# Convolution taps read from PSUM, a mixer step in a new order, and accumulators zeroed step by step

### Which function is being tuned?

```python
# x: (4, 2048, 512); mod = silu(c) @ wmod gives sa, ca, ga, sb, cb, gb
h = layernorm(x) * (1 + ca) + sa
x = x + ga * mixer(h)
h = layernorm(x) * (1 + cb) + sb
x = x + gb * moe(h)

# mixer, in chunks of 128 tokens
xn = h * rsqrt(mean(h * h) + eps) * norm_w
z, xBC, dt = split(xn @ in_proj_w.T)          # 1024, 1280, 16 columns
conv = sum(pad[:, k:k + l, :] * conv_w[:, k] for k in range(4)) + conv_b   # pad: xBC, 3 rows ahead
xs, B, C = split(conv * sigmoid(conv))
dt = softplus(dt + dt_bias)
L = exp(segsum(dt * A))                        # per head, lower triangle
y = (C B^T * L) (xs * dt) + (C state) * exp(cumsum(dt * A)) + D * xs
state = decay * state + B^T (xs * dt * decay_to_end)
y = rmsnorm(y * silu(z)) * gnorm_w
mixer = y @ out_proj_w.T

# moe: sigmoid scores, 4 of 8 groups, 8 of 64 experts for each token,
# expert = (silu(x Wg) * (x Wu)) Wd, weighted sum, plus one shared expert
```

### What was edited?

The projection's matmuls now take three more columns, kept of the chunk before in `xn_t` instead of in `raw`; their result stays in PSUM, the copies to `raw` are gone, and ScalarE's first tap and VectorE's three others read PSUM. The mask product `gm` is written back into PSUM. `gz` has two buffers. The order on TensorE, VectorE, ScalarE and GpSimd is new in many places. The accumulators are zeroed by 128 rows in each mixer step, from the queue of SyncE. (The removed lines are those of the function above.)

```diff
 # setup
-                    for dram in acc_dram:
-                        act.dma_start(dram.rearrange("(p n) d -> p n d", p=P), zeros...).then_inc(s_zero, 16)
 # SyncE, each step, ahead of the weight loads
+                        for dram in acc_dram:
+                            sp.dma_start(rows_of(dram, ws), zeros[:, 0:DM]).then_inc(s_zero, 16)
+        def group(g):
+            return range(3 * g, min(3 * g + 3, NE))
+        def raw_of(i):
+            return half((1, 0, 6, 7)[i // 3])[:, i % 3 * (OLD + P):(i % 3 + 1) * (OLD + P)]
 # GpSimd: the list scatter (q) goes ahead of r2 (c)
 # ScalarE
+                    if f is not None:
+                        act.wait_ge(S["xnT_ps"], f + 1)
+                        act.wait_ge(S["carry"], f + 1)
+                        nc.scalar.copy(xn_t[:, :, OLD:], half(0).rearrange("p (k t) -> p k t", k=KD)).then_inc(S["xnT_sb"], 1)
 ... exps, btok, then the two exps of lm, then hn2
-                    def projections(g):
-                        nc.scalar.copy(raw[:, 1 - p, 4 * g:4 * g + n, TAPS - 1:], ...).then_inc(S["raw_sb"], 1)
-                            last = nc.scalar.activation(acc[:, i, :], raw[:, 1 - p, i, 0:P], ACT.Identity,
+                            last = nc.scalar.activation(acc[:, i, :], raw_of(i)[:, 0:P], ACT.Identity,
                                                         bias=conv_b[:, i:i + 1], scale=conv_w[:, i, 0:1])
 ... xr, both tanh of z, the copy of y_t, then the square of y
 # TensorE: small products (c), transposes of xr (f), rows (c), then
+                        for g in range(XGROUPS):
+                            if g == 2 and c is not None:
+                                pe.wait_ge(S["l_exp"], 2 * c + 1)
+                            if g == 3 and t is not None:
+                                transposes()
+                            for i in group(g):
+                                for k in range(KD):
+                                    last = nc.tensor.matmul(raw_of(i), w_in[:, k, m:m + P], xn_t[:, k, :], ...)
 ... router (t), then ydiag (c) with its 16 heads, then the state product:
-                        pe.wait_ge(S["l_exp"], 2 * c + 1)
+                            pe.wait_ge(S["taps"], XGROUPS * (f + 1))
+                            pe.wait_ge(S["dt_raw"], f + 1)
                         at_least(pe, S["state_done"], c)
                         ... bank[3] <- xbc, state
 ... new states, then z, transposes of y, rank
+                    if f is not None:
+                        pe.wait_ge(S["xbc_done"], f + 1)
+                        ... transposes of xbc to bank[1], until now the first work of the next step
 ... output projection
 # VectorE: carry, then (c) small products, x1s, lm products; (e) stats; then the split of part 0 (was first)
-                tt(gm[:], half(4)[:, 0:P], tri[:], ALU.mult)
+                tt(half(4)[:, 0:P], half(4)[:, 0:P], tri[:], ALU.mult)
-                                        last = stt(out=acc[:, i, :], in0=raw[:, 1 - p, i, k:k + P], scalar=conv_w[:, i, k:k + 1],
+                                        last = stt(out=acc[:, i, :], in0=raw_of(i)[:, k:k + P], scalar=conv_w[:, i, k:k + 1],
                                                    in1=acc[:, i, :], op0=ALU.mult, op1=ALU.add)
 # VectorE: routing (t) goes ahead of the sum for y (c); state's sum goes behind y's first two sums
```

More of the change, by code:

```diff
@@ L162, in mixer @@
         ends = sb("ends", [P, NCH])
-        raw = sb("raw", [P, 2, NE, TAPS - 1 + P])
+        xn_t = sb("xn_t", [P, KD, TAPS - 1 + P])
         state = sb("state", [P, DI])
@@ L231, in _ @@
                     nc.gpsimd.memset(ones_bf[:], 1.0).then_inc(s_const, 1)
-                    nc.gpsimd.memset(raw[:], 0.0).then_inc(s_const, 1)
+                    nc.gpsimd.memset(xn_t[:], 0.0).then_inc(s_const, 1)
                     nc.gpsimd.memset(minus_half[:], -0.5).then_inc(s_const, 1)
@@ L338, in mixer @@
         RT = 3 * P
+        XGROUPS = 4
+        OLD = TAPS - 1
         passed = sem("passed")
@@ L425, in mixer @@
         names = ("ln1_stat hn_done h_half h_done ssq_done rr_done xr_done xg_half xg_done "
-                 "xnT_ps xnT_sb xbc_ps raw_sb carry tap0 conv_done conv_th xbc_done dt_raw dt_abs dt_u dt_done "
+                 "xnT_ps xnT_sb xbc_ps carry tap0 taps conv_th xbc_done dt_raw dt_abs dt_u dt_done "
                  "z_ps z_th gz_done xtok_ps xt_sb small_ps small_sb exps btok_sb etk_done rows_ps l_in "
@@ L538, in _ @@
                     sp.wait_ge(w_st[i], 32 * NSET)
-                sp.wait_ge(s_zero, 16 * (1 + NACC))
+                sp.wait_ge(s_zero, 16 * (1 + NACC * NSET))
             @block.gpsimd
@@ L590, in step @@
                         nc.gpsimd.tensor_tensor(rr[:], rre[:], minus_half[:], ALU.pow).then_inc(S["rr_done"], 1)
+                    if q is not None:
+                        wait_apart(pool, S["pos_done"], q + 1, passed)
+                        for k in range(TOPK):
+                            pool.indirect_dma_start(
+                                list_dram, bass.IndirectOffsetOnAxis(ap=pos[:, p, k:k + 1], axis=0),
+                                tok_id[:, p:p + 1], None).then_inc(list_st[p], 16)
                     if c is not None:
@@ L640, in step @@
                         nc.scalar.activation(btok[:], half(4)[:, P:2 * P], ACT.Copy, scale=col(ends, c)).then_inc(S["btok_sb"], 1)
[L641 to L644, removed]
+                    if c is not None:
+                        for j in range(2):
+                            act.wait_ge(S["rows_ps"], 2 * c + j + 1)
+                            nc.scalar.activation(lm[:, j * DI:(j + 1) * DI], (bank[3] if j == 0 else bank[1])[:], ACT.Exp).then_inc(S["l_exp"], 1)
                     if t is not None:
@@ L648, in step @@
                         nc.scalar.activation(hn2[:], x1[:, 1 - p, :], ACT.Identity, bias=nm2[:], scale=rs2[:]).then_inc(S["hn2_done"], 1)
[L649 to L652, removed]
-                    def projections(g):
[L655 to L658, removed]
                     def first_tap(g):
-                        act.wait_ge(S["raw_sb"], 3 * f + g + 1)
+                        act.wait_ge(S["xbc_ps"], XGROUPS * f + g + 1)
                         at_least(act, S["xbc_done"], f)
-                        for i in range(4 * g, min(4 * g + 4, NE)):
-                            last = nc.scalar.activation(acc[:, i, :], raw[:, 1 - p, i, 0:P], ACT.Identity,
+                        for i in group(g):
+                            last = nc.scalar.activation(acc[:, i, :], raw_of(i)[:, 0:P], ACT.Identity,
                                                         bias=conv_b[:, i:i + 1], scale=conv_w[:, i, 0:1])
@@ L687, in step @@
                         first_tap(2)
+                    if f is not None:
+                        first_tap(3)
                     if t is not None:
@@ L701, in step @@
                     if f is not None:
-                        act.wait_ge(S["conv_done"], f + 1)
+                        act.wait_ge(S["taps"], XGROUPS * (f + 1))
                         at_least(act, S["yoff_ps"], f - 1)
@@ L708, in step @@
                         nc.scalar.activation(xr[:], h[:], ACT.Copy, scale=rr[:]).then_inc(S["xr_done"], 1)
+                    if f is not None:
+                        act.wait_ge(S["z_ps"], 2 * f + 1)
+                        at_least(act, S["y_done"], f - 1)
+                        nc.scalar.activation(gz[:, 1 - p, 0:512], half(0), ACT.Tanh, scale=0.5).then_inc(S["z_th"], 1)
+                    if f is not None:
+                        act.wait_ge(S["z_ps"], 2 * f + 2)
+                        nc.scalar.activation(gz[:, 1 - p, 512:1024], half(1), ACT.Tanh, scale=0.5).then_inc(S["z_th"], 1)
+                    if c is not None:
+                        act.wait_ge(S["yT_ps"], c + 1)
+                        at_least(act, S["out_ps"], c)
+                        nc.scalar.copy(y_t[:].rearrange("p k t -> p (k t)"), bank[2][:]).then_inc(S["yT_sb"], 1)
                     if c is not None:
@@ L730, in step @@
                     if c is not None:
[L732 to L737, removed]
                         at_least(pe, S["yT_sb"], c)
@@ L744, in step @@
                         nc.tensor.matmul(half(4)[:, 2 * P + NH:2 * P + 2 * NH], ones[:], dta[:], start=True, stop=True).then_inc(S["small_ps"], 1)
+                    if f is not None:
+                        pe.wait_ge(S["xr_done"], f + 1)
+                        at_least(pe, S["gz_done"], 2 * f - 1)
+                        for k in range(KD):
+                            last = nc.tensor.transpose(half(0)[:, k * P:(k + 1) * P], xr[:, k * P:(k + 1) * P], ident[:])
+                        last.then_inc(S["xnT_ps"], 1)
+                    if c is not None:
                         at_least(pe, S["x1_done"], c)
+                        at_least(pe, S["rank_done"], c - 1)
                         for j in range(2):
@@ L755, in step, with transposes @@
```

(139 more changed lines are left out.)

39 lines of the change are left out of this document (6 added, 33 removed).

### What did one profiled run look like?

How to read it: one execution, slowest core, us unless ns; L and a number is a source line. 1 busy time by engine, 2 the same in 40 slices (tenths; PEclk the granted TensorE clock), 3 DMA queues, 4 the chain that set the end, 5 groups by cost and what they waited for, 6 DMA issues and landing times. The chain is left out here.

```text
span 6411.1 us, 109995 instructions
## 1 busy us (share of the span) xinstructions
PE 5781.9 (90%) x28797; PEld 4345.1 (68%) x28798; DVE 3957.1 (62%) x10033; ACT 2733.7 (43%) x5780; POOL 3763.9 (59%) x2980
## 2 busy tenths in 40 slices
PE   2888888888888888888859999999999999999899
PEld 0556555565565565565548888888788888888787
DVE  1888888888888888888834444444344444444355
ACT  1555555555555555555513333333333333333322
POOL 0466666666666666666645555555555555555477
PEclk8899999999999999999979999999999999999999
DMA  9243343333343333333348887887877777887687
GB/s 351 107 124 119 106 131 120 111 130 107 117 136 105 119 125 105 122 122 105 129 123 194 196 217 173 213 196 175 228 155 176 186 164 179 211 214 196 106 269 256
DMA packets 338146, 1028.39 MB, mean 160 GB/s; under 512 B 55060, under 2 KB 59412, under 8 KB 337124
## 3 DMA queue, kind: packets, MB, share of 16 engines
q1 hardware_dynamic: 175512, 669.44, 30.3%
q0 software_dynamic: 145568, 321.56, 25.7%
q10 hardware_dynamic: 16816, 34.37, 1.4%
HBM read 580.45 MB, written 444.74 MB: 160 GB/s over the span
## 5 line engine op out<-in xcount | busy, mean ns | idle before, releaser
L1324 POOL DMA_INDIRECT acc_dram<-y_e,ids x576 | 907.9, 1576 | 1115.6 <-ACT y_e L1397 680.3
L1205 PE MATMUL bank<-w_hi,x_hi 128*128 (+1 forms) x2560 | 1058.0, 413 | 0.0
L1205 PE MATMUL bank<-w_hi,x_lo 128*128 (+1 forms) x2560 | 1002.3, 392 | 0.0
L1205 PE MATMUL bank<-w_lo,x_hi 128*128 (+1 forms) x2560 | 1001.5, 391 | 0.0
L938 DVE SCALAR_TENSOR_TENSOR acc<-raw,conv_w,acc 128x128 f32<-128x128 f32 x1920 | 820.3, 498 | 7.3 <-ACT acc L665 7.3
L602 POOL DMA_INDIRECT list_dram<-tok_id,pos x512 | 633.3, 1237 | 155.9 <-issue 154.6
L1415 DVE TENSOR_TENSOR h_lo<-bank,h_hi 128x256 fp32r<-128x256 f32 x576 | 243.5, 423 | 753.5 <-ACT h_hi L1386 746.8
L1397 ACT ACTIVATE y_e<-bank,xg_e 128x512 f32<-128x512 f32 x576 | 396.4, 688 | 693.4 <-PE bank L1205 649.1
L1316 POOL DMA_INDIRECT xg_e<-h_dram,ids x576 | 572.0, 993 | 195.0 <-issue 174.1
L1391 ACT ACTIVATE th_f<-bank 128x256 f32<-128x256 f32 x576 | 221.3, 384 | 1017.6 <-PE bank L1205 964.1
L770 PE MATMUL bank<-xn_t,w_in 128*128 128x128 f32 x5120 | 590.5, 277 | 66.4 <-ACT xn_t L644 66.4
(11 more groups left out here) (248 smaller groups left out, 10997.2 us busy)
## 6 DMA issues: line engine op xcount, KB each, us to landing
hi_dram<-w_hi_m SPq DMA_DIRECT2D x130, 768.0 KB, 7.4
lo_dram<-w_raw SPq DMA_DIRECT2D x130, 768.0 KB, 8.8
w_hi<-hi_dram SPq DMA_DIRECT2D x130, 768.0 KB
w_lo<-lo_dram SPq DMA_DIRECT2D x130, 768.0 KB
w_raw<-in_w_experts_dram SPq DMA_DIRECT2D x128, 768.0 KB
acc_dram<-zeros ACTq DMA_DIRECT2D x2, 16640.0 KB, 102.5
acc_c<-acc_dram SPq DMA_DIRECT2D x128, 256.0 KB, 3.5
h_dram<-h SPq DMA_DIRECT2D x64, 288.0 KB
```

What stands on the lines that cost most here:

```text
L1205: last = nc.tensor.matmul(acc, a, b, start=(i == 0), stop=(i == len(terms) - 1))
L1324: pool.indirect_dma_start(acc_dram[r % NACC], bass.IndirectOffsetOnAxis(ap=ids[:, r:r + 1], axis=0), y[:, r % YSLOTS, :], None, compute_op ...
```

### What were the times without the change?

| what | value |
|---|---|
| time, median of 3 runs | 6409.36 us (6405.9 to 6409.71) |
| profiled execution | 6412.97 us, span 6411.1 us, mean granted TensorE clock 0.951 |
| busy share of the span | TensorE 90%, weight loads 68%, VectorE 62%, GpSimd 59%, ScalarE 43% |
| first data of the mixer on VectorE | at 143.45 us |
| first expert scatter | at 3316.4 us |
| one mixer step, from one cumulative-sum matmul (line 743) at 1999.83 us to the next at 2047.61 us | 47.78 us |
| accumulators zeroed in the setup | 2 transfers of 16640 KB |

### What did the forecast say?

The prediction took a loop between TensorE and VectorE to bound the mixer step, with TensorE's 41.8 us as floor. 6409 - 180 (mixer) - 40 (setup) = 6189 us; it predicted 6190 us, between 6070 and 6330.

### Faster or slower?

Faster: a run takes 6.5% less time than it did.

The changed kernel takes 5990.34 us (median of 4 runs, 5987.81 to 5992.14) against 6409.47 us: a ratio of 0.9347, with a 95% interval of 0.9331 to 0.9363, or 419 us less.

What follows compares the result with a forecast made beforehand.

Steps and rivals of the forecast that it cites:

- the slow taps: VectorE in the mixer: 18 of 30 taps at 0.51 us each, read as VectorE sharing SBUF with GpSimd.
- the size of the mixer's gain: Mixer step: from 47.78 us to 44.9 us, 2.8 us less, times 64 is 180 us.
- the floor: TensorE's matmuls in a mixer step, about 41.8 us, taken as the least a step can take.
- 3.5 for the taps: VectorE's taps in a mixer step: with the raw operand in PSUM, 0.31 us for all 30, 3.5 us less.
- 1.3 for the mask products: VectorE's two mask products in a mixer step, 1.86 us each, may give 1.3 us.
- the 12 taps taken as the unhindered ones: VectorE in the mixer: 12 taps took 3.74 us, 0.31 each, the duration expected for all 30 from PSUM.
- a third saving: Mixer order: weight split leaves the mask products' lead-up, routing precedes y, TensorE work fills the wait for y; not sized separately.
- a stall: TensorE in the mixer: the state product waits for all taps, the gate projection behind it; not sized in the main forecast.
- The setup: Ahead of the mixer: accumulators' 34 MB are about 88 us at 385 GB/s; 40 us counted, as the modulation's chain remains.
- the zeros cost nothing in the mixer: Zeroing the accumulators in the mixer steps, where the DMA share is 0.36, adds no time.
- The rival: Mixer: taps stay at 0.5 us, TensorE's new wait adds 2 us a step, giving 6497 us; chance of slower 0.06.

### Why was the prediction right on the direction and wrong on the size?

The forecast was 6190 us, between 6070 and 6330; the kernel took 5990.34 us, 419 us less than before and 80 us under the range.

**The main cause** of the measured gain is that VectorE's taps no longer read two operands in SBUF while GpSimd works there: with the taps' first operand alone taken from SBUF again (a tile of zeros), and everything else as changed, the kernel took 6331.87 us, which gives back 342 us of the 419 us. In the step looked at, the stretch of the taps themselves is only 1.3 us longer (9.6 against 8.3 us); 3.8 us are the routing behind them (8.2 against 4.4 us), which then met GpSimd's work, put off until the taps were done. The forecast had named this meeting of VectorE and GpSimd as its reading of the slow taps, and it holds, though not as a slower rate of 0.51 us for 18 of 30 taps: before the change 26 of 30 took 0.34 us, as in PSUM, and four took 0.86 to 1.99 us, each until a product of GpSimd ended. The Trainium skill has it on the page "SBUF — State Buffer", section "SBUF: two separate sides": VectorE with two SBUF inputs and GpSimd contend for a shared pair of ports that one of them holds for its whole instruction while the other blocks. The trace agrees: a tap of the old kernel took 1.99 us and ended 0.15 us after the GpSimd product beside it, and one GpSimd product took 6.71 us beside SBUF taps and 1.27 us beside PSUM taps.

**The step that failed** is the size of the mixer's gain: "TensorE's 41.8 us is the floor; I put the step at 44.9 us, 2.8 us less, times 64 is 180 us." The mean step fell from 47.11 to 41.38 us, 5.7 us, or 361 us over the 63 steps between the first and the last chunk's statistics. The forecast took its 2.8 us all from TensorE's idle time and none from its work. The idle time fell by 4.1 us a step (5.9 to 1.8), and the work by 1.6 us (41.2 to 39.6, in mean steps; the forecast's 41.8 us are of one longer step). Two things were missed.

- The forecast itself counted 4.8 us less on VectorE (3.5 for the taps, 1.3 for the mask products) and then cut this to 2.8, out of regard for TensorE. VectorE worked 4.9 us less in each step (40.9 to 36.0 us): the taps gave 4.9 (12.8 to 7.9) and the mask products 1.3, and other operations on it grew. The taps were sized at 3.5 because the 12 taps taken as the unhindered ones, 0.31 us each, had one of 0.86 us among them. The step followed this chain. With one of VectorE's three taps left out in the old order, VectorE worked 2.4 us less and the step fell by 2.3.
- The floor was no floor. The output projection within it took 9.48 us because it began at a granted clock of 0.50, after 6 us in which TensorE worked 1.37 us. Without that wait it took 7.03 us after the change. Three extra matmuls in the wait of the old kernel brought the granted clock over 1,200 us from 0.93 to 0.99, an entry of the projection from 756 to 597 ns and the kernel from 6408 to 6349 us, with more work done. The page "TensorE: Matmul & The Clock Gate" of the Trainium skill, section "What's actually happening", says that "activity releases the throttle", and the run with extra matmuls agrees. Standing still is not all of it here: in 8 of 28 steps of the changed kernel the clock still fell to 0.50, in the one looked at after TensorE had worked 4.28 of 4.5 us, at the end on products of 16 and 64 columns. The projection's lowered clock was worth only 59 us in the old order: VectorE's wait for it fell by 2.0 us a step, but VectorE's work grew by 0.8.

**The new order** was forecast as a third saving, and also as a stall, since the state product waits for all taps. No wait of TensorE for the taps shows in the changed kernel ahead of that product, and routing fills VectorE's own wait: with routing put back behind y, VectorE stood 1.8 us a step for the state product (0.56 us in most steps, 3.9 us in those where TensorE's clock was low) and the kernel took 6137.56 us, 147 us more. But the order and the mask products without PSUM taps are worth little: 6331.87 us, with the taps' operand in SBUF, is only 22 us under 6411.3 - 57.2 us, the kernel before less what the zeros' place gives. The order makes the PSUM taps pay; alone it pays next to nothing.

**The setup** was forecast at 40 us. With the zeros alone put back there the kernel took 6047.54 us, so they were worth 57 us. The direction and the reason held (the DMA engines full at 385 GB/s before, a share of 0.59 after), and the size was too small by 17 us. Some 40 us did come from the wait for the modulation's weights (the second half of its matmuls began at 56.30 instead of 96.16 us); left out was that the store and reload of the modulation rows and the first input, behind it, also got shorter, by 16 us of VectorE's wait (31.66 to 15.63 us). That the zeros cost nothing in the mixer was right: 41.38 us a step with them and 41.39 without.

**The rival**, taps that stay at 0.5 us and a wait of TensorE that adds 2 us a step, did not come about: a tap's mean fell from 498 to 339 ns, and no wait for the taps shows on TensorE.

What stays open: PSUM taps in the old order were not tried, nor were the mask products alone, whose 1.3 us a step are read from rows only. How much the clock that still falls after the change costs is not shown either.

### What carries over to other kernels?

Where VectorE and GpSimd both work on SBUF, look at the longest duration of an operation beside its median, and not at its mean: taps of 339 ns with some of 1987 ns among them were held up one by one. Moving one operand to PSUM can then free both engines, with more gained behind the operation than in it. Do not take a busy engine's time as a floor before its granted clock is read for each stretch. And when a buffer's new place makes one result late, find work for the engine that waits for it: here this was 147 us of the gain.

### What did the runs show of the hardware that was not expected?

- VectorE operations with both tensors in SBUF were not slowed evenly beside GpSimd: of 762 taps in 1,200 us, 661 took under 0.35 us, and the other 101 took 0.7 to 2.0 us and ended 0.15 us after a GpSimd instruction each.
- GpSimd can be shut out for a whole row of VectorE operations: a product of 1.27 us took 6.71 us (mean 6708 ns over 25 steps) beside 30 back-to-back taps with two SBUF operands.
- Behind such a row even tiny operations on VectorE are long: a sum of 8 columns took 1.28 us (mean 1277 ns over 25 steps) where 0.17 us is usual.
- Extra matmuls with a result that nobody uses made the old kernel faster, 6349 against 6408 us, because they held TensorE's clock through a wait (0.99 against 0.93 over 1,200 us).
- The granted clock fell to 0.50 also where TensorE hardly stood: after products of 16 and 64 columns, with 4.28 us of work in the 4.5 us ahead.
